# Vision tower on 8 cores: the second image pair's inverse six half steps behind the first, the first tile's chain between its last steps, and changed values, norm, router and outputs

## The edit

The second pair's inverse lags six half steps. Its last six half steps alternate with steps 0 to 5 of the first tile's chain, and the second tile's chain follows, alternating with steps 6 to 10 of the first. Further: the two norms in a row are computed from one set of moments; the value bias goes through the output projection once, into its bias; values are copied by ScalarE instead of added on VectorE; the router's chain on VectorE is shorter; eight expert units come before the spread weights, in four banks; the filling matmuls are placed anew; the Gelu function is called once on one element before step (0, 11); the first transfers are ordered anew and in three pieces; half of the output leaves from ScalarE's queue.

```diff
-FIRST_BLOCK = 4
+FIRST_BLOCK = 8
+def hidden_bank(j):
+    return j % 4 if j < FIRST_BLOCK else (j - FIRST_BLOCK) % H_BANKS
-FILL = {(0, 9): 8, (0, 11): 10, (1, 11): 4}
+FILL = {(1, 3): 8, (1, 9): 8, (0, 11): 8}
...
-        LAG = 1
+        LAG = 6
         SEQUENCE = []
-        for k in range(2 * ITERS + LAG):
-            SEQUENCE += [("I", t, k - t * LAG) for t in range(OT) if 0 <= k - t * LAG < 2 * ITERS]
+        for k in range(2 * ITERS):
+            SEQUENCE += [("I", t, k - t * LAG) for t in range(OT) if k - t * LAG >= 0]
+        for k in range(LAG):
+            SEQUENCE += [("I", 1, 2 * ITERS - LAG + k), ("C", 0, k)]
         for k in range(11):
-            SEQUENCE += [("C", 0, k), ("C", 1, k)]
+            SEQUENCE += [("C", 1, k)] + ([("C", 0, LAG + k)] if LAG + k < 11 else [])
         SEQUENCE += [("C", 0, 11)]
...
# sync: first transfers
-            for half in range(2):
+            for piece in range(PIECES):        # PIECES = 3, w_tok before pat_own
...
-            sp.dma_start(posb[:, :, :], pos).then_inc(pos_in, 16)
-            sp.dma_start(btok[:, :, :], b_tok).then_inc(pos_in, 16)
-            sp.dma_start(cst[:, :], consts).then_inc(consts_in, 16)
+            sp.dma_start(posb[:, 0, :], pos[:, 0, :]).then_inc(pos_in[0], 16)
+            sp.dma_start(btok[:, 0, :], b_tok[:, 0, :]).then_inc(pos_in[0], 16)
             for t in range(XT):
                 sp.dma_start(pt_oth[:, t, :, :], pat_oth[t]).then_inc(patches_in[OT + t], 16)
                 if t == 0:
+                    sp.dma_start(cst[:, :], consts).then_inc(consts_in, 16)
+                    sp.dma_start(posb[:, 1:3, :], pos[:, 1:3, :]).then_inc(pos_in[1], 16)
+                    sp.dma_start(btok[:, 1:3, :], b_tok[:, 1:3, :]).then_inc(pos_in[1], 16)
+                if t == 1:
                     for k, (lo, hi) in enumerate([(0, KB), (KB, D)]):
...
# tensor, chain
+                if k == 0 and t == 0:
+                    pe.wait_ge(u_sb, 2 * OWN)
+                    pe.wait_ge(attn2_in, ATTN2_IN)
+                    for g in range(NG):
+                        last = mm(bank[2][0:OR, 0:D], bv[:, g, :], wproj[1][:, g, :], start=(g == 0), stop=(g == NG - 1))
+                    last.then_inc(bias_ps, 1)
...
-                    values2(t, 0)               # end of step 4
...
-                    values2(t, 1)               # end of step 5
+                    for i in range(PER):
+                        values2(t, i)
                 if k == 6:
-                    pe.wait_ge(v2_sb, t + 1)
...
                 if k == 7:
+                    pe.wait_ge(v2_sb, t + 1)
...
# scalar
                 if k == 6:
+                    act.wait_ge(v2_ps[t], PER)
+                    copy(v2[:, images, :], C[1][0:S, :].rearrange("p (s n) -> p s n", s=PER)).then_inc(v2_sb, 1)
...
+            nc.scalar.activation(warm[:, :], idle[0:1, 0:1], ACT.Gelu).then_inc(warm_done, 1)
+            act.wait_ge(warm_done, 1)
+            chain(0, 11)
...
+            for t in range(OT):
+                act.wait_ge(outs_done, t + 1)
+                nc.scalar.dma_start(out[t * PER + 1, :, :], outs[S:S + TOK, t, :]).then_inc(out_done, 16)
# vector, chain
                 if k == 2:
-                    normalize(t, u[:, t, :], h2[:, t, :], 1, u_done)
-                    moments(t, u[:, t, :], u_done, t + 1)
-                if k == 3:
-                    normalize(t, xn2[:, t, :], u[:, t, :], 2, xn2_done)
+                    normalize(t, xn2[:, t, :], h2[:, t, :], rs2, rstd2_done[t], 1, xn2_done)
+                    normalize(t, u[:, t, :], h2[:, t, :], rsu, rstdu_done[t], 1, u_done)
...
-                    dve.wait_ge(v2_ps[t], PER)
-                    VE.tensor_tensor(v2[:, images, :], C[1][0:S, :].rearrange("p (s n) -> p s n", s=PER),
-                                    bv[:, :].unsqueeze(1).to_broadcast([S, PER, NU * UW]), ALU.add).then_inc(v2_sb, 1)
...
# vector, router (step 10)
+                    VE.tensor_scalar(lsh[:, t, :], lg[:, t, 0:E], top8[:, t, 0:1], None, ALU.subtract).then_inc(lsh_done, 1)
                     st.done(VE.tensor_copy(top2[:, t, 0:2], top8[:, t, 0:2]))
-                    st.done(VE.tensor_copy(top2[:, t, 2:8], lg[:, t, E:E + 6]))
...
-                    VE.tensor_scalar(lg[:, t, 0:E], lg[:, t, 0:E], top8[:, t, 0:1], None, ALU.subtract).then_inc(lsh_done, 1)
...
# gpsimd, chain: both factors from the same variance
-                if k in (1, 2, 8):
-                    nth = (1, 2, 8).index(k) + 1
-                    inv_sqrt(rs2[:, t:t + 1], ve2[:, t:t + 1], mv2[:, t, 1:2], nth, var2_done[t], veps2_done[t], rstd2_done[t])
+                if k == 1:
+                    inv_sqrt(rs2[:, t:t + 1], ve2[:, t:t + 1], mv2[:, t, 1:2], 1, var2_done[t], veps2_done[t], rstd2_done[t],
+                             1 + EPS, EPS * EPS)
+                    inv_sqrt(rsu[:, t:t + 1], veu[:, t:t + 1], mv2[:, t, 1:2], 1, var2_done[t], vepsu_done[t], rstdu_done[t])
+                if k == 8:
+                    inv_sqrt(rs2[:, t:t + 1], ve2[:, t:t + 1], mv2[:, t, 1:2], 2, var2_done[t], veps2_done[t], rstd2_done[t])
```

More of the change, by code:

```diff
@@ L37 @@
 PC = PD // 128
+PIECES = 3
 KB = D // 2
@@ L185, in build @@
         mv2 = sb("mv2", [OR, OT, 2])
-        ve2 = sb("ve2", [OR, OT])
-        rs2 = sb("rs2", [OR, OT])
+        ve2, veu = sb("ve2", [OR, OT]), sb("veu", [OR, OT])
+        rs2, rsu = sb("rs2", [OR, OT]), sb("rsu", [OR, OT])
         xn2 = sb("xn2", [OR, OT, D])
@@ L194, in build @@
         lg = sb("lg", [OR, OT, 2 * E])
+        lsh = sb("lsh", [OR, OT, E])
         top8 = sb("top8", [OR, OT, 8])
@@ L230, in build @@
         bk = sb("bk", [128, NG])
-        bv = sb("bv", [S, NU * UW])
+        bv = sb("bv", [128, NG, OR])
         aff = sb("aff", [KB, 4])
@@ L258, in build @@
         idle = sb("idle", [128, 256])
+        warm = sb("warm", [1, 1])
         ps = ctx.enter_context(nc.psum_tensor("ps", [128, 8, 512], F32))
@@ L269, in build, with at2_bank @@
         chain_bank = [bank[0:4], bank[4:8]]
+        def at2_bank(t, s):
+            return chain_bank[t][(0, 3)[s % PER]]
         pair_bank = [ps[:, 2:4, :], ps[:, 6:8, :]]
-        spread_bank = [bank[5], bank[6], bank[2]]
-        h_bank, y_bank, out_bank = [bank[0], bank[1], bank[3], bank[4], bank[2], bank[5]], bank[7], [bank[4], bank[0]]
-        tok_in, consts_in, pos_in = sems("tok_in", 2), sem("consts_in"), sem("pos_in")
+        spread_bank = [bank[2], bank[5], bank[6]]
+        h_bank, y_bank, out_bank = [bank[i] for i in (0, 1, 3, 4, 2, 5)], bank[7], [bank[4], bank[0]]
+        tok_in, consts_in, pos_in = sems("tok_in", PIECES), sem("consts_in"), sems("pos_in", 2)
         patches_in = sems("patches_in", OT + XT)
@@ L281, in build @@
         idle_ready = sem("idle_ready")
-        pos_ready, zeroed, zeroed2, cls_done = sem("pos_ready"), sem("zeroed"), sem("zeroed2"), sem("cls_done")
+        pos_ready, zeroed, zeroed2, cls_done = sems("pos_ready", 2), sem("zeroed"), sem("zeroed2"), sem("cls_done")
         dve_step = sem("dve_step")
         var2_done, veps2_done, rstd2_done = sems("var2_done", OT), sems("veps2_done", OT), sems("rstd2_done", OT)
+        vepsu_done, rstdu_done = sems("vepsu_done", OT), sems("rstdu_done", OT)
         var_done, veps_done, rstd_done = sem("var_done"), sem("veps_done"), sem("rstd_done")
@@ L295, in build @@
         zeroed3 = sem("zeroed3")
+        bias_ps, bias_sb = sem("bias_ps"), sem("bias_sb")
         nt_ps, nt_sb, proj_ps = sem("nt_ps"), sem("nt_sb"), sem("proj_ps")
@@ L310, in build @@
         hacc_done = sem("hacc_done")
-        cmbt_zero = sem("cmbt_zero")
+        cmbt_zero, warm_done = sem("cmbt_zero"), sem("warm_done")
         block = ctx.enter_context(nc.Block())
@@ L358, in build @@
                      "A2 A3 V0 X16 X17 V1").split()
-        POOL_ORDER = "R0 R1 R2 R3 R4 C0 N0 N1 R5 N2 N3 R6 N4 N5 R7 N6 N7 R8 N8 N9 R9 N10 N11 N12 N13 N14 N15 N16 N17".split()
-        LAG = 1
+        POOL_ORDER = "R2 R3 R4 C0 N0 N1 R5 N2 N3 R6 N4 N5 R7 N6 N7 R8 N8 N9 R9 N10 N11 N12 N13 N14 N15 N16 N17".split()
+        LAG = 6
         SEQUENCE = []
-        for k in range(2 * ITERS + LAG):
-            SEQUENCE += [("I", t, k - t * LAG) for t in range(OT) if 0 <= k - t * LAG < 2 * ITERS]
+        for k in range(2 * ITERS):
+            SEQUENCE += [("I", t, k - t * LAG) for t in range(OT) if k - t * LAG >= 0]
+        for k in range(LAG):
+            SEQUENCE += [("I", 1, 2 * ITERS - LAG + k), ("C", 0, k)]
         for k in range(11):
-            SEQUENCE += [("C", 0, k), ("C", 1, k)]
+            SEQUENCE += [("C", 1, k)] + ([("C", 0, LAG + k)] if LAG + k < 11 else [])
         SEQUENCE += [("C", 0, 11)]
@@ L375, in spread_copy, with run_sequence @@
                         spread_bank[i][:, 0:n * OWN_COLS].rearrange("p (e n) -> p e n", e=n))
-        def run_sequence(inverse, chain):
-            for kind, t, k in SEQUENCE:
+        def run_sequence(inverse, chain, last=len(SEQUENCE)):
```

(96 more changed lines are left out.)

2 lines of the change are left out of this document (removed).

## What the kernel has to compute

```python
h = tok(x, W, b, emb)                  # 32 images, 36 patches of 768 numbers + class token, D = 192
h = h + nystrom_attention(ln(h))       # 12 heads; softmax matrix inverted by 6 iterations:
    z = xT / (max(colsum) * max(rowsum))       # maxima over all images and heads
    for _ in range(6):
        xz = x @ z
        z = 0.25 * z @ (13 I - xz @ (15 I - xz @ (7 I - xz)))
h = h + ffn(ln(h))
def ffn(x):
    qkv = ln(x, g1, b1) @ in_proj.T + in_bias          # so two norms in a row reach in_proj
    x = x + softmax_attention(qkv) @ out_proj.T + out_bias
    xm = ln(x, g2, b2)
    p = softmax(xm @ router.T + rb); the two largest of 8 experts, renormalised -> combine
    return x + sum_e combine[:, e] * (gelu(xm @ w1[e] + c1[e]) @ w2[e] + c2[e])
```

## Baseline

| | |
|---|---|
| time, median of 3 runs | 223.22 us (222.34 to 227.14) |
| the profiled execution | 222.09 us, its span on the slowest core 220.3 us (others from 215.9) |
| busy share of the span: PE, PEld, DVE, ACT, POOL | 85%, 72%, 46%, 33%, 22% |
| chain that ended last: PE, issue, DVE, DMA, ACT, POOL | 76%, 5%, 5%, 4%, 3%, 2% |
| mean of one operation in the inverse: DVE L1028, ACT L788 (x_sb), POOL L1210 | 387, 361, 628 ns |
| last operation of DVE (L1161) | begins at 213.21 us, takes 0.35 us |
| bytes moved by DMA | 17.22 MB, 99% of the DMA engines' time from 6 to 20 us |

### Its profile

How to read it: one execution, slowest core, us unless ns; L and a number is a source line. 1 busy time by engine, 2 the same in 40 slices (tenths; PEclk the granted TensorE clock), 3 DMA queues, 4 the chain that set the end, 5 groups by cost and what they waited for, 6 DMA issues and landing times.

```text
span 220.3 us, 6120 instructions; the slowest of 8 cores (215.9 to 220.3 us)
## 1 busy us (share of the span) xinstructions
PE 186.9 (85%) x2632; PEld 159.1 (72%) x2632; DVE 101.2 (46%) x351; ACT 72.4 (33%) x196; POOL 48.3 (22%) x94
## 2 busy tenths in 40 slices
PE   6739999999989999877678199969979899999960
PEld 4538898787957868767576077748878899999950
DVE  0034367939594767644443722363560633333410
ACT  2001672453737521232223143022035433334410
POOL 5072231523232243353530700000400000000000
PEclk9997999999999999999999855555579999999996
DMA  5999999920000000000002970060000000000000
GB/s 120 271 282 336 185 241 307 346 98 0 1 0 3 0 4 4 6 3 6 3 6 52 326 267 3 0 214 0 0 4 0 3 0 4 0 3 3 0 6 18
DMA packets 7275, 17.22 MB, mean 78 GB/s; under 512 B 1566, under 2 KB 3152, under 8 KB 7248
## 3 DMA queue, kind: packets, MB, share of 16 engines
q1 hardware_dynamic: 7248, 16.83, 25.6%
HBM read 16.71 MB, written 0.11 MB: 76 GB/s over the span
## 4 chain that ended last, share of the span: by engine, by line
PE 76%; issue 5%; DVE 5%; DMA 4%; ACT 3%; POOL 2%; SPq 2%; DVEq 0%; ACTq 0%; POOLq 0%
PE ps L618 10%; PE ps L744 9%; PE ps L760 9%; PE ps L482 7%; PE ps L530 5%; DMA pt_oth_sb<-pat_oth 4%; PE ps L460 4%; PE ps L538 4%; PE ps L511 4%; PE ps L456 3%; PE ps L512 3%; PE ps L635 2%; PE ps L623 2%; PE ps L667 2%; PE ps L679 2%
## 5 line engine op out<-in xcount | busy, mean ns | idle before, releaser
L1152 DVE TENSOR_TENSOR ht_sb<-ht_sb,cb_sb 128x152 f32<-128x152 f32 x48 | 14.1, 317 | 23.4 <-ACT ht_sb L906 23.0
L906 ACT ACTIVATE ht_sb<-ps,b1t_sb 128x152 f32<-128x152 f32 x48 | 16.0, 384 | 22.2 <-PE ps L744 20.6
L482 PE MATMUL ps<-wtok_sb,pt_oth_sb 128*126 128x192 f32 x96 | 18.7, 348 | 3.6 <-DMA pt_oth_sb<-pat_oth 3.6
L744 PE MATMUL ps<-xm_sb,w1t_sb 64*128 64x152 f32 x288 | 21.0, 295 | 0.6 <-ACT cb_sb L788 0.6
L744 PEld LDWEIGHTS ps<-xm_sb,w1t_sb 64*128 64x128 f32 x288 | 19.0, 187 | 2.5 <-issue 2.5
L760 PE MATMUL ps<-ht_sb,w2t_sb 128*64 128x152 f32 x288 | 20.6, 295 | 0.0
L482 PEld LDWEIGHTS ps<-wtok_sb,pt_oth_sb 128*126 128x126 f32 x96 | 17.1, 203 | 4.1 <-DMA pt_oth_sb<-pat_oth 4.0
L760 PEld LDWEIGHTS ps<-ht_sb,w2t_sb 128*64 128x64 f32 x288 | 18.3, 137 | 1.1 <-issue 1.1
L1210 POOL TENSOR_TENSOR v_sb<-x_sb,cst_sb 128x228 f32<-128x228 f32 x24 | 14.5, 628 | 20.3 <-ACT x_sb L788 15.3
L618 PE MATMUL ps<-w_sb,v_sb 64*38 64x38 f32 x576 | 13.1, 198 | 5.9 <-issue 5.5
L1180 POOL TENSOR_TENSOR ex_sb<-ex_sb,rz_sb 114x304 f32<-114x304 f32 (+1 forms) x18 | 11.5, 640 | 26.6 <-DVE rz_sb L964 26.6
(11 more groups left out here) (153 smaller groups left out, 303.0 us busy)
## 6 DMA issues: line engine op xcount, KB each, us to landing
w1t_sb<-w SPq DMA_DIRECT2D x8, 576.0 KB, 11.2
w2t_sb<-w SPq DMA_DIRECT2D x8, 576.0 KB, 5.1
pt_oth_sb<-pat_oth SPq DMA_DIRECT2D x8, 378.0 KB, 10.6
wqk_sb<-wqk SPq DMA_DIRECT2D x4, 192.0 KB, 8.9
wtok_sb<-w_tok SPq DMA_DIRECT2D x2, 288.0 KB, 4.8
pickt_sb<-pick SPq DMA_DIRECT2D x1, 512.0 KB
posb_sb<-pos SPq DMA_DIRECT2D x1, 288.0 KB, 6.0
btok_sb<-b_tok SPq DMA_DIRECT2D x1, 288.0 KB, 8.1
```

The costliest lines, as they stand in the source:

```text
L482: last = mm(emb_bank[i % 2][0:m, 0:D], src, wtok[:, k, :], start=(k == 0), stop=(k == PC - 1))
L744: last = mm(h_bank[(j + i) % H_BANKS][:, 0:OWN_COLS], w1t[rows, e, f // 2, c, :], xm[rows, c, :], start=(c == 0), stop=(c == KC - 1))
L906: nc.scalar.activation(ht[:, j % RING, :], h_bank[j % H_BANKS][:, 0:OWN_COLS], ACT.Gelu, bias=b1t[:, e, f:f + 1])\
L1152: VE.tensor_tensor(ht[:, j % RING, :], ht[:, j % RING, :], cb[:, j // FC, :], ALU.mult).then_inc(hc_done, 1)
```

## On the chip

New time over old: 1.0078, so slower.

The changed kernel takes 224.6 us (median of 20 runs) against 223.14 us before (20 runs). The ratio is 1.0078, with a 95% interval of 1.0043 to 1.0112: slower by under one per cent, where 210.0 us had been forecast. A program on all eight cores has a second, slower state, in which the cores of one die show a lower clock (two runs of the changed kernel took 244 us in it), so every ratio here is that of the fast runs alone. The profiled execution's span is 220.9 us on the slowest core.

The account below looks back on a forecast made before the run. It took three stretches to bound the kernel: the inverse, both tiles' chain to the second router, and the wait until the experts go on. Sum: 223.2 - 9.4 - 3.8 = 210.0 us, range 203 to 217.

Parts of the forecast that it names:

- The inverse ends near 126 us: Both pairs' inverse: 8.5 us alone, 16 us alternating, 15 to 16 us shared with the first tile; ends 7.5 us later.
- From there to the second router 26 us: Inverse's end to second router: one tile's chain with the other's rest in its gaps; router at 152 us, 9 us earlier.
- The clock may be low for part of that: Inverse's end to second router: the 26 us were taken for a clock that is low for part of it.
- The other way the time might go: First pair alone: TensorE too little busy, clock halves through the inverse, about 226 us; any slower outcome had chance 0.03.
- the norm's wait holds up the next even step: Inverse's last six half steps, shared with the first tile's steps 0 to 5: 15 to 16 us instead of 8.5.
- Four more expert units ahead of the spread weights: Behind the second router: four more expert units run in the router's shadow, saving 1.75 us.
- A shorter router: The router behind the chains: made shorter, it saves about 1 us.
- Transfers and outputs 1 us: Kernel's start and end: transfers at the start and the output at the end save about 1 us together.
- All side changes together: Expert units, router, transfers and output save 3.8 us; one round of moments and power up to L1046 saves about 2 us.

## Looking back

### Why the prediction was wrong

The main cause of the measured outcome: the new order puts the wait for the first tile's norm into the second pair's inverse. TensorE stands still there for 2.99 us, the granted clock falls from 1.00 to 0.50 (2.4 to 1.2 GHz) at 116.6 us on the slowest core, and nearly all work up to 143.9 us runs at half speed, the second pair's last three half steps among it. With the hole filled by 14 matmuls on zeros the kernel took 216.3 us, with it shortened to 0.69 us by one swap in GpSimd's order (the inverse's shift ahead of the two norm factors) 214.5 us, against 224.6 us. The changed kernel with the lag back at one half step and the filling matmuls back in their old places took 217.2 us, and with the holes of that order filled too 206.5 us.

This is most of why the forecast gain did not come: of the 14.6 us between 224.6 and the forecast 210.0 us, 10 us came back with GpSimd's swap. It is not the whole difference to the kernel before, whose clock was low too: for 34.1 us from the first half step to the second router, against 37.6 us after the change. The other part is the order itself, with its filling matmuls. On cores with the same mean clock of 0.79 this stage took 79.7 us after the change and 73.6 to 74.8 us before it.

Point by point:

- *The inverse ends near 126 us, since the last six half steps share the order with the first tile's chain.* It ended at 127.0 us, but that the two agree is luck. The forecast counted 40 us from a start at 86.0 us, which was that of one late core; it took 43.8 us from 83.2 us (in the medians 42.4 us, against 32.9 us before). Up to half step 6 of the second pair it was 26.1 us instead of 24.5 us, and from there 17.7 us instead of 15 to 16 us. The wait for the norm was foreseen, the halved clock behind it was not.
- *From there to the second router 26 us, because one tile's share of the 30 us of TensorE work at the half clock goes away.* This step failed. It took 36.5 us (127.0 to 163.5 us). Reordering removes no TensorE work: it can only move it into holes. In the stage from the first half step to the second router TensorE was already busy for 59.1 of 75.4 us. After the change it was busy for 64.9 of 80.3 us, so its idle time fell by 1.0 us only. Busy time grew by more filling matmuls (6.5 us for 3.4 us before), three half steps at 1.82 instead of 1.07 us, and a new bias product of 0.9 us, 6.3 us together. On top, the second tile's chain could not start until 132.2 us, behind 5.3 us of the first tile's scores and values. With GpSimd's swap, which left 0.69 us of the hole, the stretch was still 31.7 us (123.9 to 155.5 us), and the clock was low for 13.6 us of it.
- *The clock may be low for part of that.* It was counted as a detail inside the 26 us. It was the largest term that the runs show. Filling the first holes so that it held for longer took 7 us off the changed kernel from the hole to the second router (45.9 to 38.7 us), 10.7 us off the one with a lag of one half step (217.2 to 206.5 us), and 8.8 us off the kernel before (222.1 to 213.3 us).
- *The other way the time might go: the clock falls while the first pair runs alone, and the time is 226 us.* The price was near the outcome by luck, for the place was wrong. With one pair alone the clock stayed at 1.00 (TensorE busy for 6.97 of the 9 us from 86 to 95 us). It fell in the step that shares the order with the norm. That the norm's wait holds up the next even step stood in the same prediction as a wait of some microseconds; what such a hole does to the clock could be read from the kernel before, whose clock fell on all eight cores inside the hole of 4.10 us behind the inverse.
- *Four more expert units ahead of the spread weights save 1.75 us.* Right: from the second router to the first experts behind the spread weights it was 10.9 us in both, with the first layer of eight units done instead of four, and the experts behind took 37.4 instead of 39.4 us. *A shorter router saves 1 us.* That isn't seen in the 10.9 us.
- *Transfers and outputs 1 us.* Not seen: the inverse began at 83.2 instead of 83.7 us in the median of the cores, but the tail behind VectorE's last operation was 7.2 instead of 6.7 us.
- *All side changes together, 3.8 us and 2 us for the norm's round.* The size was right: with the lag and the filling places put back the kernel is 4 us faster than before, and 6 to 7 us faster with the holes of both filled.

The Trainium skill, "TensorE: Matmul & The Clock Gate", section "What's actually happening", says that "the default state is throttled, and activity releases the throttle". The fall at the hole agrees. The return agrees only in part: on the slowest core TensorE had no idle time from 117.64 to 137.6 us in the changed kernel, 20.0 us, and the clock stayed at 0.50; it returned at 143.9 us, behind matmuls on zeros. On two other cores it returned at 134.1 and 135.7 us, ahead of theirs.

What stays open: how much of the 8 us between the two orders with their holes treated (214.5 and 206.5 us) is the order and how much the clock, 0.90 against 0.97 in the stage. At 0.90 the 69.7 us stage holds about 14 us at the half clock (twice the missing 0.10 of 69.7 us), which I estimate could give back at most half of that, 7 us, and less where other engines bound it; the stages differ by 8.9 us. Single cores come nearer: one with the lag of six at 0.95 takes 66.8 us, two with the lag of one at 1.00 take 59.4 and 61.5 us. By the same estimate the first could give back 3.3 us, so 2 to 4 us are left. So the lag of six is at best level and probably behind. It wasn't tried with all its holes filled, and the runs do not part the order from its filling places.

### What to carry to other kernels

Before an order of work is changed, add up the busy time of the bounding engine in the stage: at an unchanged clock the hidden work can't be more than that engine's idle time, here 16 of 75 us. In each new order look for the first hole of TensorE ahead of a long stretch, since all work behind it pays; one small step of an idle engine placed ahead of a wait, or a dozen matmuls on zeros in the hole, was worth more here (8 to 10 us) than the whole reordering. Compare two orders on cores with the same granted clock: much of what looks like the order can be the clock. One order for all engines is simple, but where two independent chains meet in it, an engine may need an order of its own.

### What the runs showed of the hardware

- The granted clock fell with a single hole of 2.99 us on all eight cores of the changed kernel, between 1.0 us before the end of the hole and 1.7 us behind it. With a lag of one half step it fell with two holes, of 1.79 and 1.37 to 1.52 us; on the slowest core already 0.2 us before the first ended. Through the regular pauses of 0.92 to 1.47 us in the inverse it stayed at 1.00, but for one core of the kernel with GpSimd's swap, where it was low from 110.8 to 114.2 us.
- Uninterrupted TensorE work did not bring it back for 20 us on the slowest core of the changed kernel: half steps, projections and scores. It returned during or behind the filling matmuls on six cores, and without them on the others. In the kernel without the filling ahead of the second tile's step 3 it was low for 3.4 us on two cores, for 17 us on four and for 48 us on two.
- In the inverse, whose matmul records take about 20 ns each, TensorE pauses after each 128 of them. The chain of waits of the changed kernel shows it (start, us, what), and the kernel before has the same pauses of 0.92 to 1.19 us. Nothing that the profile shows releases them:

```profile
96.70 1.47 issue
98.16 2.54 PE ps L635 x128
100.70 1.19 issue
```
